# Splitting selected fp32 weights into two fp16 parts after the transpose instead of before it

**Profiler page.** How to read it: one execution, slowest core, us unless ns; L and a number is a source line. 1 busy time by engine, 2 the same in 40 slices (tenths; PEclk the granted TensorE clock), 3 DMA queues, 4 the chain that set the end, 5 groups by cost and what they waited for, 6 DMA issues and landing times.

```text
span 253.2 us, 3080 instructions; the slowest of 8 cores (247.1 to 253.2 us)
## 1 busy us (share of the span) xinstructions
PE 188.0 (74%) x1056; PEld 99.0 (39%) x1056; DVE 219.5 (87%) x329; ACT 171.4 (68%) x189; POOL 182.0 (72%) x145
## 2 busy tenths in 40 slices
PE   0005079869939969977569895994998986998794
PEld 0004044324414434446455543443553542444351
DVE  3789899817926999998999999999999999999971
ACT  2306889875985986279997659588584694928630
POOL 2579669745992999509936777999959999799600
PEclk9999757968997999997799999998999999799999
DMA  4999976999994010000000001010100100001101
GB/s 89 300 324 332 316 223 144 298 316 330 329 274 149 0 47 3 4 3 0 0 3 0 0 3 41 0 45 1 41 3 0 41 14 28 3 0 41 41 11 74
DMA packets 13510, 24.50 MB, mean 97 GB/s; under 512 B 2736, under 2 KB 3760, under 8 KB 12976
## 3 DMA queue, kind: packets, MB, share of 16 engines
q1 hardware_dynamic: 13488, 24.19, 30.9%
HBM read 22.09 MB, written 2.10 MB: 96 GB/s over the span
## 4 chain that ended last, share of the span: by engine, by line
DVE 39%; PE 33%; issue 14%; ACT 7%; DMA 4%; SPq 1%; POOL 1%; DVEq 0%; ACTq 0%
DVE leaf L669 23%; PE acc L910 22%; DMA xs<-x 4%; DVE area L766 4%; PE acc L928 3%; DVE mk L648 3%; PE acc L929 3%; PE acc L930 3%; DVE st L699 3%; PE tp L855 2%; DVE area L726 2%; DVE b L635 1%; ACT unread L439 1%; ACT w_hl L456 1%; ACT area L447 1%
## 5 line engine op out<-in xcount | busy, mean ns | idle before, releaser
L669 DVE COPY_PREDICATED leaf<-mk,leaf 128x1024 f32<-128x1024 uint8 (+1 forms) x119 | 142.7, 1241 | 2.1 <-ACT leaf L405 0.2
L315 POOL TENSOR_SCALAR leaf<-b,lutd,lut 128x1024 f32<-128x1024 uint8 x91 | 109.4, 1213 | 29.5 <-DVE leaf L669 20.6
L910 PE MATMUL acc<-area,q_area 128*128 128x512 f16 x256 | 63.1, 411 | 10.3 <-issue 9.2
L405 ACT ACTIVATE leaf<-b,lut,lutd 128x1024 f32<-128x1024 uint8 x37 | 43.6, 1234 | 7.9 <-DVE b L635 4.9
L308 POOL TENSOR_TENSOR w_hl<-leaf,w_hl 128x1024 f16<-128x1024 f32 (+1 forms) x17 | 33.4, 1964 | 17.1 <-ACT w_hl L456 17.0
L910 PEld LDWEIGHTS acc<-area,q_area 128*128 128x128 f16 x256 | 26.3, 105 | 45.6 <-issue 19.5
L430 ACT ACTIVATE area<-area,par,der 128x2048 uint8<-128x2048 f32 (+1 forms) x16 | 32.7, 2084 | 8.1 <-PE acc L910 5.4
L456 ACT ACTIVATE w_hl<-leaf 128x1024 f16<-128x1024 f32 (+1 forms) x18 | 17.1, 958 | 23.0 <-DVE leaf L669 23.0
L855 PE MATMUL tp<-ident,w_hl 128*128 128x128 f16 x256 | 18.9, 230 | 13.0 <-POOL w_hl L308 13.0
L840 PE MATMUL acc<-ident,area 128*128 128x128 f16 x64 | 7.2, 302 | 28.5 <-DVE area L726 28.5
L928 PE MATMUL acc<-area 128*128 128x512 f16 x64 | 25.0, 391 | 3.1 <-ACT area L447 3.0
(11 more groups left out here) (88 smaller groups left out, 216.6 us busy)
## 6 DMA issues: line engine op xcount, KB each, us to landing
area<-ctx SPq DMA_DIRECT2D x16, 1024.0 KB, 10.3
xs<-x SPq DMA_DIRECT2D x4, 1024.0 KB, 12.3
out<-q_area SPq DMA_DIRECT2D x8, 256.0 KB, 2.0
qw<-planes SPq DMA_DIRECT2D x4, 256.0 KB, 3.3
lut<-lut SPq DMA_DIRECT2D x1, 64.0 KB, 4.3
par<-par SPq DMA_DIRECT2D x1, 3.0 KB, 3.0
bia<-bias SPq DMA_DIRECT2D x1, 4.0 KB, 14.6
```

The lines of the kernel that those rows point to most:

```text
L315: G.tensor_scalar(leaf[:, i], b0_bytes(n), lutd[:, n // 2, i:i + 1], lut[:, n // 2, 2 * i:2 * i + 1], ALU.mult, ALU.add).then_inc(pool_lea ...
L405: A.activation(first_leaf(n) if i == 0 else leaf[:, i], b0_bytes(n), ACT.Identity, bias=lut[:, n // 2, 2 * i:2 * i + 1], scale=lutd[:, n / ...
L669: V.copy_predicated(L[dst][:, part], mk_bytes[:, bit - 1, part], L[src][:, part]).then_inc(selected, 1)
L910: last = T.matmul(acc[:, t], q1T[:, t, k], q2[:, c % 2, k], start=k == 0, stop=k == KT - 1)
```

**Timings so far.**

| what | value |
|---|---|
| device time, median of 3 runs | 253.05 us (252.63 to 253.29) |
| profiled execution, its own time | 254.97 us |
| span of its slowest core | 253.2 us (cores 247.1 to 253.2) |
| DVE busy | 219.5 us (87%) |
| PE busy, matmuls | 188.0 us (74%) |
| POOL busy | 182.0 us (72%) |
| ACT busy | 171.4 us (68%) |
| POOL's subtractions, 17 | 33.4 us |
| DVE's predicated copies, 119 | 142.7 us, mean 1241 ns |
| ACT's high copies, 18 | 17.1 us |
| ACT's leaves, each | 1.23 us |
| ACT's copies of transposed halves, each | 1.02 us |
| chain that ended last | DVE 39%, PE 33%, issue 14%, ACT 7%, DMA 4% |

**Computes.**

```python
def reference(x, ctx, g_xattn, g_ffn, s1, z1, s2, z2, qweight, lut4, lut8, bias):
    # fake-quantized product: q(layernorm(x)) @ q(ctx)
    x = x + tanh(g_xattn[0]) * (fake_quant(layernorm(x), s1, z1) @ fake_quant(ctx, s2, z2))
    # weights: table lookup by bit planes; one norm test per row chooses 4 or 8 bits
    h = layernorm(x)
    mask = norm(h) > 64
    y = where(mask, h @ dequant(qweight, lut8, 8).T, h @ dequant(qweight, lut4, 4).T) + bias
    return x + tanh(g_ffn[0]) * y
```

**Change tried.** The chosen fp32 leaf is transposed whole by PE, into two PSUM banks. ACT copies the banks to fp16, which is the high part, already in its final place. PE then multiplies that high part by a negative identity and accumulates into the same banks, which leaves the rest in PSUM, and ACT copies it to the low part. The staging tile w_hl, POOL's subtraction, and DVE's subtraction for the last half unit are gone. The buffer of a leaf is now free when PE has transposed it, where before it was free when POOL had subtracted. Some steps move: on PE the transposes of units 1, 2, 13 and 14 stand at other places, and on ACT the high copies stand behind the transposes that they read.

```diff
...
@@ -60,7 +59,8 @@
 Y_BANKS = 2
 
 
-FILL_AFTER = {0: 4, 2: 5, 5: 6, 8: 7, 10: 8, 13: 9, 16: 10, 19: 11, 22: 12, 25: 13, 27: 14, 28: 15}
+FILL_AFTER = {0: 4, 2: 5, 5: 6, 8: 7, 10: 8, 13: 9, 16: 10, 19: 11, 22: 12, 24: 13, 26: 14, 28: 15}
+SUBTRACT_AFTER = {half + 1: m for half, m in FILL_AFTER.items() if m != UNITS - 1}
 X1_AFTER = {0: (2, 3), 2: (4, 5), 5: (6, 7)}
 
 X1_OUT_AFTER = {4: (0, 1), 5: (2, 3), 7: (4, 5), 8: (6, 7)}
...
@@ -297,16 +296,11 @@
             pool.memset(ones[:, :], 1.0).then_inc(ones_ready, 1)
             pool.memset(ident[:, :], 0.0).then_inc(ident_zero, 1)
             pool.memset(ident32[:, :], 0.0).then_inc(ident_zero, 1)
-            pool.wait_ge(ident_zero, 2)
-            for eye in (ident, ident32):
-                pool.affine_select(out=eye[:, :], in_=eye[:, :], compare_op=ALU.not_equal, fill=1.0, base=0,
+            pool.memset(negative[:, :], 0.0).then_inc(ident_zero, 1)
+            pool.wait_ge(ident_zero, 3)
+            for eye, one in ((ident, 1.0), (ident32, 1.0), (negative, -1.0)):
+                pool.affine_select(out=eye[:, :], in_=eye[:, :], compare_op=ALU.not_equal, fill=one, base=0,
                                    pattern=[[-1, P]], channel_multiplier=1).then_inc(ident_ready, 1)
-            def w_low(n, v=0):
-
-                pool.wait_ge(w_hi, split(n, v))
-                part = parts(n)[v]
-                G.tensor_tensor(w_hl[:, n % 2, 1, part], first_leaf(n)[:, part], w_hl[:, n % 2, 0, part], ALU.subtract).then_inc(w_lo, 1)
-
             def leaf_made(n, i):
 
                 freed = dict(LEAF_ORDER)[i]
@@ -371,17 +365,13 @@
             scale(7)
             leaves(1)
             for n in range(2, UNITS):
-                w_low(n - 2)
                 if n - 3 in Y_AFTER:
                     out_add(Y_AFTER[n - 3])
                 leaves(n)
                 if n == 5:
                     for m in POOL_ROWS:
                         n_rows(m)
-            w_low(LAST - 1, 0)
-            w_low(LAST - 1, 1)
             out_add(Y_AFTER[LAST - 2])
-            w_low(LAST, 0)
 
         @block.scalar
         def _(act):
@@ -398,7 +388,7 @@
                 for i in act_leaves(n)[::-1]:
                     if i == 0 and n >= 2:
 
-                        act.wait_ge(w_lo, n - 1)
+                        act.wait_ge(w_full, 2 * (n - 2) + 2)
                     if i:
 
                         act.wait_ge(selected, SELECTS * (n - 1) + dict(LEAF_ORDER)[i])
@@ -439,35 +429,27 @@
                     A.activation(unread[:, :], xs[:, t, c * NC:(c + 1) * NC], ACT.Square, bias=shift[:, t:t + 1],
                                  accum_out=sums[:, 1, t, c:c + 1]).then_inc(x1_squared, 1)
 
-            def w_copy(n, halves=range(2)):
-                o, h = n // 2, n % 2
-                for v in halves:
-                    act.wait_ge(w_full, 2 * n + v + 1)
-                    k = 8 * h + 4 * v
-                    A.activation(wT(o)[:, k:k + 4].rearrange("p k e m -> p (k e m)"), tph[:, v], ACT.Copy).then_inc(w_out, 1)
-
-            def w_high(n, v=0):
-
-                act.wait_ge(selected, SELECTS * (n + 1 + (v if n == LAST else 0)))
-                if n >= 2:
-
-                    act.wait_ge(w_full, 2 * (n - 2) + 2)
-                part = parts(n)[v]
-                A.activation(w_hl[:, n % 2, 0, part], first_leaf(n)[:, part], ACT.Copy).then_inc(w_hi, 1)
+            def w_high(n, v=slice(0, 8)):
+                act.wait_ge(w_full, 2 * n + v.stop // 4)
+                A.activation(w_blocks(n, v, 0), w_banks(v), ACT.Copy).then_inc(w_hi, (v.stop - v.start) // 4)
+
+            def w_low(n, v=slice(0, 8)):
+                act.wait_ge(w_rest, 2 * n + v.stop // 4)
+                A.activation(w_blocks(n, v, 1), w_banks(v), ACT.Copy).then_inc(w_out, (v.stop - v.start) // 4)
 
             def unit_step(n):
+                if n <= EARLY:
+                    w_low(n - 1)
                 w_high(n)
-                if n <= EARLY:
-                    w_copy(n - 1)
                 if n == LAST - 2:
-                    w_copy(n)
+                    w_low(n)
                 leaves(n + 2)
                 for o in X1_OUT_AFTER.get(n, ()):
                     x1_copy(o)
                 if n in Y_AFTER:
                     y_scale(Y_AFTER[n])
                 if n >= EARLY and n != LAST - 2:
-                    w_copy(n)
+                    w_low(n)
 
             def y_scale(o):
                 act.wait_ge(f_done, o + 1)
@@ -518,31 +500,30 @@
             leaves(1)
             ctx_scale(0, 2)
             ctx_scale(0, 3)
-            w_high(0)
             for j in range(PIECES):
                 ctx_scale(1, j)
             leaves(2)
             ctx_scale(2, 0)
             ctx_scale(2, 1)
-            w_copy(0)
+            w_high(0)
             ctx_scale(2, 2)
             ctx_scale(2, 3)
+            w_low(0)
             x1_square(0)
             w_high(1)
             leaves(3)
             for j in range(PIECES):
                 ctx_scale(3, j)
             x1_square(1)
-            w_copy(1)
+            w_low(1)
+            x1_square(2)
             w_high(2)
-            x1_square(2)
             leaves(4)
             x1_square(CH - 1, PAIRS[0])
             root(3, slice(0, 2))
             n_rows(0)
             n_rows(1)
-            w_copy(2)
-            w_high(3)
+            w_low(2)
             x1_square(CH - 1, PAIRS[1])
             n_high(0)
             root(4, slice(2, 4))
@@ -552,17 +533,18 @@
             n_rows(3)
             for n in range(2, HALVES):
                 n_high(n)
+                if n == 4:
+                    w_high(3)
                 if n + 2 < HALVES and n + 2 not in POOL_ROWS:
                     n_rows(n + 2)
             act.wait_ge(bias_in, 16)
             for n in range(4, LAST - 1):
                 unit_step(n)
-            for v in range(2):
-                w_high(LAST - 1, v)
-            w_copy(LAST - 1)
-            for v in range(2):
+            w_high(LAST - 1)
+            w_low(LAST - 1)
+            for v in (slice(0, 4), slice(4, 8)):
                 w_high(LAST, v)
-                w_copy(LAST, (v,))
+                w_low(LAST, v)
 
         @block.vector
         def _(dve):
@@ -816,10 +798,6 @@
             for _ in selects:
                 pass
 
-            dve.wait_ge(w_hi, split(LAST, 1))
-            part = parts(LAST)[1]
-            V.tensor_tensor(w_hl[:, LAST % 2, 1, part], first_leaf(LAST)[:, part], w_hl[:, LAST % 2, 0, part], ALU.subtract).then_inc(w_lo_last, 1)
-
             for o in range(len(Y_AFTER), OT):
                 dve.wait_ge(f_done, o + 1)
                 dve.wait_ge(x1_out, o + 1)
@@ -842,19 +820,20 @@
 
             def w_fill(n, halves=range(2)):
                 for v in halves:
-                    if n == LAST and v:
-                        pe.wait_ge(w_lo_last, 1)
-                    else:
-                        pe.wait_ge(w_lo, split(n, v if n in HALVED else 0))
+                    pe.wait_ge(selected, SELECTS * (n + 1 + (v if n == LAST else 0)))
                     if n:
 
                         pe.wait_ge(w_out, 2 * (n - 1) + v + 1)
                     for k in range(4):
-                        for e in range(2):
-                            i = 2 * k + e
-                            last = T.transpose(tph[:, v, i * P:(i + 1) * P],
-                                               w_hl[:, n % 2, e, (4 * v + k) * P:(4 * v + k + 1) * P], ident[:, :])
+                        last = T.matmul(tp[:, v, k * P:(k + 1) * P], first_leaf(n)[:, (4 * v + k) * P:(4 * v + k + 1) * P],
+                                        ident32[:, :], start=k == 0, stop=True, is_transpose=True, skip_group_check=True)
                     last.then_inc(w_full, 1)
+
+            def w_subtract(n, halves=range(2)):
+                for v in halves:
+                    pe.wait_ge(w_hi, 2 * n + (v + 1 if n == LAST else 2))
+                    T.matmul(tp[:, v].rearrange("p (k m) -> p k m", m=P), negative[:, :], w_blocks(n, slice(4 * v, 4 * v + 4), 0),
+                             start=False, stop=True, skip_group_check=True).then_inc(w_rest, 1)
 
             def n_fill(t, u):
 
...
@@ -912,6 +891,8 @@
                             last.then_inc(a_done, 1)
                     if j in fills:
                         w_fill(fills[j])
+                    if j in subtracts:
+                        w_subtract(subtracts[j])
 
             def ffn(n):
 
@@ -928,15 +909,21 @@
                         T.matmul(dst, w[:, 0], nT[:, k, 0], start=k == 0, stop=False)
                         T.matmul(dst, w[:, 0], nT[:, k, 1], start=False, stop=False)
                         last = T.matmul(dst, w[:, 1], nT[:, k, 0], start=False, stop=k == KT - 1)
+                        if n == LAST - 1 and v == 1 and k == 8 * h + 5:
+                            w_subtract(LAST, (0,))
                         if n == LAST and v == 0 and k == 8 * h + 1:
```

(36 more changed lines are left out.)

**Outcome.** Slower: a run takes 0.66% more time than it did.

The changed kernel takes 255.01 us (median of 17 runs, 253.44 to 256.96); the kernel before, timed beside it, 253.14 us (17 runs). The ratio is 1.0066, with a 95% interval of 1.0042 to 1.009. The change makes the kernel slower by 0.66%, about 1.7 us, where 257.3 us, 4.2 us more, was forecast. Some executions of a kernel show a lower clock on part of the cores and take longer; the ratios in this document leave them out. The spans of the slowest cores of the two profiled executions are both 253.2 us, because the profiled execution of before (254.97 us) took 1.8 us more than its median, and that of after (255.01 us) did not; so the two traces are compared by stage.

The account below looks back on a forecast made before the run. VectorE was taken to set the pace from about 118 us, so its later arrival there counts: 253.05 + 4.6 (ScalarE's order) - 0.5 (dropped copy) + 0.2 (end) = 257.3 us, between 252.3 and 260.8.

Parts of the forecast that it names:

- the right sign: Whole kernel: the forecast that the change makes it slower, given a chance of 0.75, against 0.16 for faster.
- a first product that ends 4.1 us later: First product, early chunks: 4.6 us later through ACT's reordered work, less at most 0.5 us for a dropped copy.
- VectorE sets the pace of the steady units: From about 118 us to the selection's end: VectorE paces, 77 copies taking 97.6 us in 105 to 235 us; pitch unchanged.
- The rival: Late VectorE copies fall from 1310 to 1241 ns without GpSimd's subtraction, saving 5.3 us: 247.7 us; faster had chance 0.16.
- The end costs 0.2 us: Kernel's end: two TensorE subtractions of 0.22 us per unit against a shorter chain of copies, +0.2 us in all.
- ACT's new order puts off the first product by 4.6 us: Scaling of ctx chunk 3 starts near 89 us, not 80.06; additions move from 94.24 to about 98.8, +4.6 us.
- The 0.5 us: ScalarE ahead of the last squares: a dropped copy returns at most 0.5 us.

**Why the prediction had the right sign and too large a size.**

The main cause first. The kernel is slower because of the new path of the last two units, which goes from PE's transpose to ACT's copy, PE's subtraction and ACT's second copy. Behind the last selection nothing is left to hide it: from the end of that selection to DVE's last sum were 6.18 us before and 7.52 us after on the slowest core, and 1.06 us of this pass between the start of the last subtraction and the matmul behind it. The time from the selection of unit 14 to DVE's last sum grew from 16.75 to 18.34 us, mean of the eight cores. With the old path put back for units 14 and 15 alone, the kernel took 253.44 us, 0.9997 (0.9958 to 1.0036) of the kernel before, and this time was 16.75 us again.

So the right sign is luck. The forecast took it from a first product that ends 4.1 us later, which came out about even; the loss came from the end, which it had put at 0.2 us.

- *VectorE sets the pace of the steady units, so POOL's and ACT's savings bring nothing there.* Right. POOL's busy time fell from 182.0 to 149.4 us and ACT's from 171.4 to 156.0 us; DVE's 77 late copies took 97.6 us before and 97.7 us after, 1310 ns each. The rival, in which POOL's subtractions stretched these copies, is refuted by the same number. It also rested on a misreading: the 1241 ns to which the copies were to fall is a mean over 14 copies of half the size (723 ns), and all 105 whole ones took 1310 ns in the mean. The Trainium skill, page "SBUF — State Buffer", section "Who interferes with whom", says that a DVE instruction with two SBUF inputs contends with a GpSimd one that reads SBUF. These copies have their masks in PSUM and only one input in SBUF, and the trace agrees: they did not change.

- *The end costs 0.2 us.* This step failed. It weighed two subtractions of 0.22 us against a shorter chain of copies, and left out that PE has to wait for ACT's second copy. For unit 14 this wait (1.26 us on the slowest core) is no longer than PE's waits for POOL had been (1.28 and 0.50 us). For the last half unit, where PE had gone straight on, the subtraction and the wait of 0.69 us behind it are new. The term was +1.6 us, mean of the cores; it holds 0.7 and 0.9 us more on two cores, on one of which DVE waited 0.89 us for a leaf that ACT made too late.

- *ACT's new order puts off the first product by 4.6 us, less 0.5 us.* This step failed most: the wait is there, but its size is wrong. ACT's scaling of chunk 3 did start 8.05 us after the end of chunk 1 on the slowest core (9 us was forecast), and DVE did wait 0.90 us for it. But the sum held the end of chunk 1 at 80.0 us, and it came at 75.97 us, and it took 2.44 us for a centring that then lasted 0.69 us. The additions started at 91.90 us, not 98.8. Over the eight cores the mask of unit 15 started 1.4 us earlier than in the profiled execution of before, which was itself 1.8 us above its kernel's median. So the first product came out about even, where +4.1 us was forecast. The 0.5 us was not measured by itself.

- *What paid for the order.* PE's pause at the jump over its conditional block fell from 3.10 to 0.30 us in chunk 1 and from 2.18 us to nothing in chunk 2, mean of the cores; a new one of 0.85 us came in chunk 3. Behind the long pause in chunk 1 the granted clock had also fallen to 0.50 on four cores, the slowest among them, where 64 matmuls took 15.67 us instead of 13.99; after the change it did not do so there on any.

- *Why the pauses shrank.* In chunk 1 the data loads do this. The leaf of unit 2, and behind it the scaling of ctx chunk 2, now wait for unit 0's transposes, so the loads of chunk 3 that follow them start later and leave a gap of about 1.5 to 5 us. On the slowest core no data moved from 66 to 68 us. The 16 KB packet of instructions behind which PE goes on started 1.5 to 3.1 us ahead of the jump, where before the change it had started from 0.2 us ahead of the jump to 1.5 us behind it. At the jump itself the loads were back, at over 250 GB/s in the 2 us ahead of it on six cores. With the loads of chunk 3 held back in the kernel before, this pause went on seven of eight cores; with extra loads over the jump in the changed kernel it came back, 1.8 to 4.6 us on all of them. Transposing units 0 and 1 twice did not bring it back. In chunk 2 the loads of ctx were over in both kernels. There the packet started 0.4 to 0.6 us ahead of the jump before, when sixteen short transposes stood right ahead of it, and 2.4 to 3.1 us ahead after, when long matmuls did. A load of 256 KB also ran just ahead of the jump before (124 to 129 GB/s in the last 2 us) and not after (20 at most); with the transposes doubled it did so again on two cores, long matmuls ahead of the jump, and there was no pause. So the short transposes are the likelier cause, but no run changed them alone. The cause in chunk 2 and that of the new pause in chunk 3 stay open.

- *What the order costs by itself.* With the conditional block left out of both kernels there are no pauses. The mask of unit 15 then starts 0.95 us later with the change, mean of the cores, and 2.4 us later on the latest core (226.04 against 223.68 us), in one execution each. The kernels' times are 3.6 us apart (249.77 and 246.18 us, three and two executions), of which the end is 1.3 us. So the price lies between 1 and 2.4 us, not at 4.1 us.

- *The centring.* Before, DVE's centring lasted 2.42 to 2.46 us on all eight cores, while POOL worked on a piece whose record starts within 0.02 us of it; after, with no such piece beside it, 0.69 or 0.70 us on all of them. The Trainium skill, page "SBUF — State Buffer", section "Who interferes with whom", says that for such operations "Whoever issues first gets the shared pair for the whole instruction" and the other is blocked. The trace agrees in that DVE was held up: POOL's piece took 1.91 us, and DVE ended 0.55 us behind it on the slowest core. Who issued first it does not show, as POOL's record starts 0.01 or 0.02 us earlier on four cores and DVE's on three.

**What to carry to other kernels.**

Price the end of a kernel by itself, step by step, down to the copy behind which the last matmuls wait: a path that costs nothing for fourteen units was the whole loss here in the last two, and the old path, which keeps more engines busy, was the better one there. A forecast that shifts one row by a new wait has to ask what else shifts with it, the loads above all. If nothing can be said of that, the shift is an upper bound and not the expected value.

**What the runs showed of the hardware.**

PE's pause at a taken jump over 272 matmuls was 2.4 to 3.9 us in the kernel before where data loads ran up to the jump, and up to 6.3 us with extra loads. It was 0 to 1.0 us in the changed kernel and 0 to 1.2 us with loads held back, where the loads had a gap in the few us ahead of the jump. With sixteen short transposes and a load of 256 KB right ahead of the jump it was 2.0 to 2.8 us. Straight code shows no pause even at 322 GB/s. Each pause of the two kernels ended 0.9 to 1.6 us behind a 16 KB packet of instructions. So long code that isn't executed is not free, and its price moves with loads that have nothing to do with it. The Trainium skill, page "Runtime: NRT & Kernel Launch", section "Instruction fetch mechanics", says that code comes in blocks of 16 KiB over a DMA queue, and that a taken branch out of the loaded pages forces a fetch before execution goes on. The trace agrees with it: the page of the profile before has 16 packets of instructions with 0.26 MB, 16 KB each, and each pause ends behind one.
